# Attention on Trainium2: two of GpSimd's four additions of probabilities become adding DMAs, and GpSimd joins the narrow steps

## The chip, the cores and the metric

One core of one Trainium2 chip runs the whole program. The metric is device time in microseconds (us) from the start to the end of one execution. The core's engines run side by side and meet at semaphores: TensorE (matmuls, PE in the profile), VectorE (DVE), ScalarE (ACT), GpSimd (POOL), SyncE (SP, which issues the DMAs), and 16 DMA engines that carry out transfers.

## What is computed

A transformer block on x of 4 x 1024 x 512 with cross-attention to a context of the same shape and a routed feed-forward layer, in float32:

```python
x = x + _L0_xattn_ref(_layernorm(x, axis=-1), ctx_1024, ctx_1024, Wq, Wk, Wv, bv, Wo, bo)
x = x + _L0_ffn_ref(_layernorm(x, axis=-1), controller, f1, bias, f2)
...
scores = jnp.einsum('bhsd,bhtd->bhst', qh, kh) * scale
mask = jnp.triu(jnp.ones((Sq, Sq), dtype=bool), k=0).at[0, 0].set(False)
scores = jnp.where(mask, -jnp.inf, scores)
probs = jax.nn.softmax(scores, axis=-1)
out = jnp.einsum('bhst,bhtd->bhsd', probs, vh)
```

There are 16 heads of 32 columns. A query sees only earlier keys (query 0 sees key 0), so about half of the score blocks are never made. The change touches only the softmax's denominators: the sums of the exponentials over the keys.

## The kernel before, in words

Three stages follow one another: projections of queries, keys and values; attention; then the output projection, the routing and the experts. The attention stage, lines 1319 to 1339 for SyncE and the loops over `it` on the other engines, has 16 iterations (`NIT`): 4 batch entries times 4 groups of 4 heads (`HG`).

**Steps.** An iteration works through 12 steps (`STEPS`, line 944). A step k is a block of 128 keys against the queries of one half (512 queries) that may see them, for all four heads. Steps 0 to 3 belong to the first half, 4 to 11 to the second. Steps 5, 7, 9, 11 and 4 are 512 queries wide, step 6 is 384, step 8 is 256 and step 10 is 128 wide (`SPAN`); the narrow ones cover the last columns of the half. Exponentials are kept transposed, keys on the 128 partitions and queries along the row.

**The way of a step.** TensorE makes the scores (`score`, L1749) into a shared bank of its accumulator memory; ScalarE takes the exponential into a slot of `p_t` (`exponential`, L1638); GpSimd sets masked entries of diagonal blocks to zero (`mask`, L1366 and L1370; steps 0, 1, 2, 3, 4, 6, 8, 10); TensorE multiplies by the values (`values`, L1768), and sums the exponentials over the keys by a matmul with ones (`sums`, L1788). `p_t` has four slots (`SLOTS_P`), step k uses slot k % 4, so step k's exponential must wait until everything has read step k - 4. Scores and the chunks below go through six banks in a ring, in the order in which TensorE makes them (`place_next`, L1178); a matmul that comes to a bank again waits for what read it.

**Sums that GpSimd takes over.** In all iterations but the last, the wide steps 4, 5, 7, 9 and 11 are not summed on TensorE one by one. GpSimd adds their exponentials (`join`, L1385): 4 + 5 into `p_sum`, then 7, 9 and 11 into it, and TensorE sums `p_sum` once, after step 11. VectorE does a similar thing for steps 2 and 3 of the first half (`pair_up`, L1480, `p_pair`).

**Order.** TensorE works in six groups of two steps. In `full_width(it, g)` it makes the scores of the next group, and between them score chunks for the row maxima of the next iteration (`chunk`, L1729, reduced by VectorE at L1499 and L1502); then come the values and sums of the group. GpSimd's order is written out at L1394 to 1403: it goes through the diagonal steps, masks each, and behind the mask of steps 4, 6, 8 and 10 does the additions of steps 5, 7, 9 and 11. Each engine runs its own instructions in order, and a wait holds up all that stand behind it on that engine. SyncE issues all DMAs: at an iteration's start the loads of queries, keys and values for the iteration after the next (`load`, L1232), the stores of the output, and twice an iteration an 8 KB transfer of a row of negated maxima into the query tile (`place_row`, L1254).

**Semaphores that the change touches:** `exp_done`, `masked`, `joined` (GpSimd's additions), `step_done` (a step's tiles are no longer read by TensorE). ScalarE waits for `joined` before it writes over a slot that an addition reads (L1636), TensorE waits for it before it sums `p_sum` (L1784).

Of the kernel before, what the change touches and what calls it, by code (L numbers as in the profile page):

```python
# [12 lines left out]
P = 128  # L13
B, S, D = 4, 1024, 512
H, HD = 16, 32
HG = 4
# [919 lines left out]
def project_attend_route(nc, a, m, keep):  # L936
# [31 lines left out]
    MASK0 = {k: n for n, k in enumerate(DIAG)}  # L968
    MASKS = len(DIAG)

    JOINS = [5, 7, 9, 11]
    JOINS_AFTER = {4: [5], 6: [7], 8: [9], 10: [11]}
    BASE, LAST = 4, NS - 1
    JOINED = {BASE: 0, **{k: n for n, k in enumerate(JOINS)}}
    FIRST_SUM = {0: 0, 1: min(k for k in range(BASE, NS) if k not in JOINED or k == LAST)}

    INVERSIONS = {1: 1, 3: 0}
    PAIR = (2, 3)
# [29 lines left out]
    with ExitStack() as ctx:  # L1008
# [75 lines left out]
        t_hi = put("t_hi", [P, KD, CH], F32R, o_at)  # L1084
        t_lo = put("t_lo", [P, KD, CH], F32R, sum_at)
        p_pair = put("p_pair", [P, HG, SPAN[PAIR[1]][1]], F32, tried_at)
        bank = ctx.enter_context(nc.psum_tensor("p2_bank", [P, 8, 512], F32))
        SHARED, AHEAD_BANKS = 6, 3
        OB, DB = 6, 7
# [49 lines left out]
        masked = sem("masked")  # L1139
        joined = sem("joined")  # L1140
        paired = sem("paired")
        step_done = sem("step_done")
        values_done = sem("values_done")
        mx_filled = sem("mx_filled")
# [94 lines left out]
        with nc.Block() as block:  # L1239
# [107 lines left out]
            def _(pool):  # L1347
# [25 lines left out]
                def join(it, k):  # L1373
                    n, w = JOINED[k], SPAN[k][1]
                    if n == 0 and it > 0:
                        pool.wait_ge(step_done, it * NS)
                    pool.wait_ge(exp_done, it * UNIT0[NS] + UNIT0[k] + UNITS[k])
                    if n == 0:
                        pool.wait_ge(masked, it * MASKS + MASK0[BASE] + 1)
                    else:  # L1380
                        pool.wait_ge(joined, it * len(JOINS) + n)
                    if k in DIAG:
                        pool.wait_ge(masked, it * MASKS + MASK0[k] + 1)
                    first = pt[:, BASE % SLOTS_P] if n == 0 else p_sum[:, :, CH - w:CH]
                    pool.tensor_tensor(p_sum[:, :, CH - w:CH], first, pt[:, k % SLOTS_P, :, 0:w], ALU.add).then_inc(joined, 1)  # L1385

                def divide(it, half):
                    pool.wait_ge(spread, it * 2 + half + 1)
# [5 lines left out]
                for it in range(NIT):  # L1394
                    for k in DIAG:
                        mask(it, k)
                        if k in (1, 3) and it > 0:
                            divide(it - 1, 0 if k == 1 else 1)
                        if k == 8 and it == NIT - 1:
                            divide(it, 0)  # L1400
                        if it < NIT - 1:
                            for other in JOINS_AFTER.get(k, ()):
                                join(it, other)
                router.gpsimd_tiles(pool)
                divide(NIT - 1, 1)
                router.gpsimd(pool)
# [194 lines left out]
            def _(act):  # L1601
# [25 lines left out]
                def exponential(it, k, u):  # L1627
                    w, m = SPAN[k][1], TOGETHER[k]
                    n = it * UNIT0[NS] + UNIT0[k] + u
                    act.wait_ge(scored, n + 1)  # L1630
                    if it == 0 and k == 2 and u == 0:
                        act.wait_ge(k_stored, 32 * NCH)
                    if u == 0 and it * NS + k >= SLOTS_P:
                        act.wait_ge(step_done, it * NS + k - SLOTS_P + 1)
                        old = (it * NS + k - SLOTS_P) // NS, (k - SLOTS_P) % NS
                        if old[1] in JOINED and old[0] < NIT - 1:  # L1636
                            act.wait_ge(joined, old[0] * len(JOINS) + JOINED[old[1]] + 1)
                    act.activation(pt[:, k % SLOTS_P, u * m:(u + 1) * m, 0:w],  # L1638
                                   bank[:, RINGS["score", n][0], 0:m * w].rearrange("p (m w) -> p m w", m=m), ACT.Exp,
                                   scale=SCALE).then_inc(exp_done, 1)  # L1640
# [66 lines left out]
            def _(pe):  # L1707
# [46 lines left out]
                def values(it, k):  # L1754
# [8 lines left out]
                    for h in range(HG):  # L1763
                        if k in DIAG:
                            pe.wait_ge(masked, it * MASKS + MASK0[k] + 1)
                        else:
# [1 line left out]
                        mm = pe.matmul(bank[h * HD:(h + 1) * HD, OB, c0:c0 + w], vt[it % SLOTS][:, j, h * HD:(h + 1) * HD],  # L1768
                                  pt[:, k % SLOTS_P, h, 0:w], start=(k in (0, 4)), stop=(k in (3, NS - 1)),
                                  tile_position=(0, h * HD), skip_group_check=True)  # L1770
                    if k in JOINED and k != LAST and it < NIT - 1:
                        mm.then_inc(step_done, 1)
                    if k in (3, NS - 1):
                        mm.then_inc(values_done, 1)
# [1 line left out]
                def sums(it, k):  # L1776
                    c0, w = SPAN[k][0] - CH * STEPS[k][0], SPAN[k][1]
                    from_joined = k == LAST and it < NIT - 1
                    from_pair = k == PAIR[1] and it < NIT - 1
                    if k == PAIR[0] and it < NIT - 1:  # L1780
                        w -= SPAN[PAIR[1]][1]
                        pe.wait_ge(paired, it + 1)
# [1 line left out]
                        pe.wait_ge(joined, (it + 1) * len(JOINS))  # L1784
                    first_sum = k in (0, BASE) if it == NIT - 1 else k in FIRST_SUM.values()
                    for h in range(HG):
                        of = p_sum[:, h] if from_joined else p_pair[:, h] if from_pair else pt[:, k % SLOTS_P, h, 0:w]
                        mm = pe.matmul(bank[h * HD:(h + 1) * HD, DB, c0:c0 + w], ones[:], of,  # L1788
                                       start=first_sum, stop=(k in (3, NS - 1)),
                                       tile_position=(0, h * HD), skip_group_check=True)  # L1790
# [88 lines left out]
                for it in range(NIT):  # L1879
                    for g, group in enumerate(GROUPS):  # L1880
                        full_width(it, g)
                        for k in group:
                            values(it, k)
                            if (k == LAST or k not in JOINED) and k != PAIR[0] or it == NIT - 1:
                                if k == PAIR[1] and it < NIT - 1:
                                    sums(it, PAIR[0])
                                sums(it, k)
# [85 lines left out]
```

## Time and profile before

| | us |
|---|---|
| median of 3 runs | 1139.82 |
| lowest and highest run | 1137.43 and 1141.36 |
| the profiled execution | 1145.62 |
| its span, first to last instruction | 1143.8 |
| TensorE's mean granted clock in it | 0.989 of full speed |

All rows come from the one profiled execution, in us from its span's start. "busy" is time in which an engine has an instruction under way; a wait, a register or a DMA issue is not busy time. A row of instructions names engine, line of the kernel, operation and tiles as out<-in. DMA share is the mean busy share of the 16 DMA engines, so 1.00 is all of them. A float32 matmul of the program gives two records.

### The profile page before, as it was taken

The numbers are of one execution on the slowest core, as the hardware profiler recorded it, in microseconds if no ns is written. First come the engines' busy times: TensorE is split into PE (matmuls) and PEld (weight loads), VectorE is DVE, ScalarE is ACT, GpSimd is POOL, SyncE is SP. The second block draws the span as 40 slices with busy tenths as digits, with TensorE's granted clock in tenths as the row PEclk, the third lists the DMA queues.
The fourth block names the chain that finished last, engine by engine and source line by source line (L and its number), as shares of the span: only waits on it lengthen the run. The fifth ranks groups of instructions, "written<-read, shape, count | busy, mean of one in ns | idle before, by whom it ended". The sixth has DMA issues, their size and how long they took to land.

```text
span 1143.8 us, 27720 instructions
## 1 busy us (share of the span) xinstructions
PE 1092.8 (96%) x10784; PEld 762.2 (67%) x10784; DVE 879.0 (77%) x2229; ACT 600.0 (52%) x1100; POOL 527.9 (46%) x330
## 2 busy tenths in 40 slices
PE   7999999999899999999999999999999997888797
PEld 5788788888565556556656555565688886775454
DVE  6756766676588888888888888886588886668677
ACT  4222223222566666666666666677444435456675
POOL 1000000010478888887788887876466550000234
PEclk9999999999899999999999999999999999998999
DMA  8878896769745566665555566622499886652867
GB/s 290 302 261 280 307 351 231 246 235 295 193 99 119 117 135 149 149 148 112 117 120 118 130 148 149 149 78 75 156 329 301 288 292 201 199 167 58 271 193 251
DMA packets 167616, 223.35 MB, mean 195 GB/s; under 512 B 10688, under 2 KB 95168, under 8 KB 167488
## 3 DMA queue, kind: packets, MB, share of 16 engines
q1 hardware_dynamic: 167488, 221.62, 66.3%
q8 instruction: 84, 1.38, 0.5%
q14 instruction: 44, 0.36, 0.1%
HBM read 143.69 MB, written 77.63 MB: 193 GB/s over the span
## 4 chain that ended last, share of the span: by engine, by line
PE 80%; DVE 9%; DMA 4%; issue 4%; ACT 1%; SPq 1%; DVEq 0%; POOL 0%; ACTq 0%
PE p_bank L1729 12%; PE p_bank L1749 11%; PE p_bank L1768 10%; PE p_bank L1812 7%; PE p_bank L1813 7%; PE p_bank L1814 7%; PE p_bank L868 4%; PE p_bank L1788 4%; DVE tried L1499 3%; PE p_bank L390 2%; PE p_bank L353 2%; PE p_bank L351 2%; PE p_bank L844 2%; PE p_bank L352 2%; PE p_bank L880 2%
## 5 line engine op out<-in xcount | busy, mean ns | idle before, releaser
L1638 ACT ACTIVATE p_t<-p_bank 128x512 f32<-128x512 f32 (+1 forms) x608 | 305.8, 586 | 131.5 <-PE p_bank L1749 129.6
L1499 DVE CUSTOM_DVE_ANT_0 tried<-p_bank,ban 128x512 bf16<-128x512 f32 (+3 forms) x512 | 228.2, 485 | 70.4 <-PE p_bank L1729 70.3
L1729 PE MATMUL p_bank<-k_stack,q_stack 96*128 96x512 f32 (+3 forms) x768 | 235.8, 367 | 1.3 <-ACT p_t L1638 0.9
L1749 PE MATMUL p_bank<-q_stack,k_stack 97*128 97x512 f32 (+3 forms) x768 | 218.0, 355 | 7.1 <-DVE mx_e L1499 4.6
L1385 POOL TENSOR_TENSOR p_sum<-p_sum,p_t 128x2048 f32<-128x2048 f32 x45 | 207.0, 4600 | 3.8 <-ACT p_t L1638 3.8
L1729 PEld LDWEIGHTS p_bank<-k_stack,q_stack 96*128 96x128 f32 x768 | 136.6, 190 | 75.4 <-issue 33.5
L1502 DVE TENSOR_REDUCE mx_ab<-p_bank 128x1 f32<-128x512 f32 x256 | 163.7, 683 | 0.0
L1749 PEld LDWEIGHTS p_bank<-q_stack,k_stack 97*128 97x128 f32 x768 | 132.7, 191 | 37.7 <-DVE mx_e L1499 13.3
L1768 PE MATMUL p_bank<-p_t,v_tile 128*32 128x512 f32 (+3 forms) x1536 | 156.2, 493 | 0.9 <-POOL p_t L1366 0.9
L1370 POOL TENSOR_SCALAR_AFFINE_SELECT p_t<-p_t 128x512 f32<-128x512 f32 x112 | 71.7, 641 | 74.3 <-ACT p_t L1638 74.3
L1353 POOL MEMSET k_stack<- 1x4096 f32 x1 | 3.5, 3517 | 219.8 <-DVE c_lo L1567 219.8
L612 POOL TENSOR_TENSOR kept_o_sum<-kept_o_sum,kept_x_in 128x512 f32<-128x512 f32 x18 | 22.9, 1284 | 169.3 <-ACT kept_o_sum L702 169.2
L759 DVE STREAM_TRANSPOSE y_rows<-kept_wide 128x1024 f32<-128x1024 f32 x64 | 73.5, 1211 | 13.6 <-PE p_bank L880 13.4
L1768 PEld LDWEIGHTS p_bank<-p_t,v_tile 128*32 128x32 f32 x1536 | 40.0, 109 | 60.0 <-issue 42.9
L1385 POOL TENSOR_TENSOR p_sum<-p_t 128x2048 f32<-128x2048 f32 x15 | 69.0, 4603 | 21.5 <-ACT p_t L1638 21.5
L696 ACT COPY kept_wide<-p_bank 128x1024 f32<-128x1024 f32 x60 | 57.3, 1023 | 25.4 <-PE p_bank L868 23.3
L1788 PE MATMUL p_bank<-p_t,ones 128*32 128x128 f32 (+3 forms) x816 | 65.3, 392 | 0.0
L1392 POOL TENSOR_TENSOR o_n<-o_sb,r_sb 128x512 f32<-128x512 f32 x32 | 53.4, 1670 | 9.4 <-DVE r_sb L1470 9.4
L1812 PE MATMUL p_bank<-c_hi,w_hi 128*128 128x512 f32 x128 | 51.6, 403 | 6.2 <-DVE wk_lo L1516 6.2
L1668 ACT CAST q_hi_s<-p_bank 128x512 fp32r<-128x512 f32 x32 | 18.8, 586 | 70.6 <-PE p_bank L1814 70.6
L1570 DVE TENSOR_TENSOR q_lo_s<-p_bank,q_hi_s 128x512 fp32r<-128x512 f32 x32 | 22.0, 690 | 43.6 <-ACT q_hi_s L1668 43.6
L351 PE MATMUL p_bank<-wo_hi,o_hi 128*128 128x512 f32 x128 | 55.3, 432 | 0.0
(139 smaller groups left out, 2084.9 us busy)
## 6 DMA issues: line engine op xcount, KB each, us to landing
q_stack<-q_hi SPq DMA_DIRECT2D x64, 256.0 KB, 6.3
k_stack<-k_hi SPq DMA_DIRECT2D x30, 512.0 KB, 9.8
x_in<-in_x SPq DMA_DIRECT2D x8, 1024.0 KB, 9.7
x_t<-in_x_t SPq DMA_DIRECT2D x8, 1024.0 KB, 9.0
k_hi<-k_hi_s SPq DMA_DIRECT2D x8, 1024.0 KB, 5.5
k_lo<-k_lo_s SPq DMA_DIRECT2D x8, 1024.0 KB, 7.5
v_rows<-v_out SPq DMA_DIRECT2D x8, 1024.0 KB, 7.8
q_hi<-q_hi_s SPq DMA_DIRECT2D x8, 1024.0 KB, 4.2
```

The lines of the kernel that those rows point to most:

```text
L351: pe.matmul(bank[:, A + i % 2], oh, wo_hi[:, k], start=(k == 0), stop=False)
L1385: pool.tensor_tensor(p_sum[:, :, CH - w:CH], first, pt[:, k % SLOTS_P, :, 0:w], ALU.add).then_inc(joined, 1)
L1499: dve.tensor_tensor_reduce(scrap, got, ban0[:] if i == 0 else ban[:, CH - w:CH], 1.0, -3e38, ALU.add, ALU.max, to[:, col:col + 1]).then_in ...
L1502: dve.tensor_reduce(to[:, col:col + 1], got, AX.X, ALU.max).then_inc(mx_read, 1)
L1638: act.activation(pt[:, k % SLOTS_P, u * m:(u + 1) * m, 0:w], bank[:, RINGS["score", n][0], 0:m * w].rearrange("p (m w) -> p m w", m=m), AC ...
L1729: pe.matmul(bank[:, to, 0:w], qs[it % SLOTS][0:R, i * P // CH, h, i * P % CH:i * P % CH + P], ks[it % SLOTS][0:R, h, t0:t0 + w], start=Tru ...
L1749: mm = pe.matmul(bank[:, to, h % m * w:(h % m + 1) * w], ks[slot][0:R + 1, h, j * P:(j + 1) * P], qs[slot][0:R + 1, sh, h, CH - w:CH], sta ...
L1768: mm = pe.matmul(bank[h * HD:(h + 1) * HD, OB, c0:c0 + w], vt[it % SLOTS][:, j, h * HD:(h + 1) * HD], pt[:, k % SLOTS_P, h, 0:w], start=(k ...
L1788: mm = pe.matmul(bank[h * HD:(h + 1) * HD, DB, c0:c0 + w], ones[:], of, start=first_sum, stop=(k in (3, NS - 1)), tile_position=(0, h * HD ...
L1812: pe.matmul(out, lh, rh, start=(k == 0), stop=False)
L1813: pe.matmul(out, lh, rl, start=False, stop=False)
L1814: mm = pe.matmul(out, ll, rh, start=False, stop=(k == KD - 1))
```

## The change

The additions of steps 7 and 9 become DMAs that GpSimd issues: each adds the slot of `p_t` into `p_sum`, 128 partitions x 2048 float32 (1 MB), inside on-chip memory. The additions of steps 5 and 11 stay. New is a tile `p_narrow` of 256 columns: GpSimd adds step 8 to the last 256 columns of step 6, then step 10 to its last 128 columns. TensorE sums only the first 128 columns of step 6, nothing of step 8, and `p_narrow` in step 10's place. The last iteration is left as it was. New semaphores are `sent` (16 for each transfer that has landed) and `narrow_done`.

```diff
-    JOINS = [5, 7, 9, 11]
-    JOINS_AFTER = {4: [5], 6: [7], 8: [9], 10: [11]}
+    JOINS = [5, 11]
+    JOINS_AFTER = {4: [5], 10: [11]}
+    SENT = [7, 9]
+    SENT_AFTER = {6: 7, 8: 9}
+    NARROW = [8, 10]
+    NARROW_BASE = 6
...
+        p_narrow = put("p_narrow", [P, HG, SPAN[NARROW[0]][1]], F32, tried_at + HG * SPAN[PAIR[1]][1] * 4)
...
                     else:
                         pool.wait_ge(joined, it * len(JOINS) + n)
-                    if k in DIAG:
-                        pool.wait_ge(masked, it * MASKS + MASK0[k] + 1)
+                        pool.wait_ge(sent, (it + 1) * 16 * len(SENT))
...
+                def send(it, k):
+                    n = SENT.index(k)
+                    pool.wait_ge(exp_done, it * UNIT0[NS] + UNIT0[k] + UNITS[k])
+                    pool.wait_ge(joined, it * len(JOINS) + 1)
+                    pool.wait_ge(sent, (it * len(SENT) + n) * 16)
+                    pool.dma_start(p_sum[:].rearrange("p h s -> p (h s)"), pt[:, k % SLOTS_P].rearrange("p h s -> p (h s)"),
+                                   accum_op=ALU.add).then_inc(sent, 16)
+
+                def narrow_join(it, k):
+                    n, w = NARROW.index(k), SPAN[k][1]
+                    wide = SPAN[NARROW_BASE][1]
+                    pool.wait_ge(masked, it * MASKS + MASK0[k] + 1)
+                    if n == 0:
+                        if it > 0:
+                            pool.wait_ge(step_done, it * NS)
+                        first = pt[:, NARROW_BASE % SLOTS_P, :, wide - w:wide]
+                    else:
+                        pool.wait_ge(narrow_done, it * len(NARROW) + n)
+                        first = p_narrow[:, :, SPAN[NARROW[0]][1] - w:SPAN[NARROW[0]][1]]
+                    pool.tensor_tensor(p_narrow[:, :, SPAN[NARROW[0]][1] - w:SPAN[NARROW[0]][1]], first,
+                                       pt[:, k % SLOTS_P, :, 0:w], ALU.add).then_inc(narrow_done, 1)
...
                         if it < NIT - 1:
+                            if k in NARROW:
+                                narrow_join(it, k)
                             for other in JOINS_AFTER.get(k, ()):
                                 join(it, other)
+                            if k in SENT_AFTER:
+                                send(it, SENT_AFTER[k])
...
                         if old[1] in JOINED and old[0] < NIT - 1:
                             act.wait_ge(joined, old[0] * len(JOINS) + JOINED[old[1]] + 1)
+                        if old[1] in SENT and old[0] < NIT - 1:
+                            act.wait_ge(sent, (old[0] * len(SENT) + SENT.index(old[1]) + 1) * 16)
+                        if old[1] in (NARROW_BASE, *NARROW) and old[0] < NIT - 1:
+                            act.wait_ge(narrow_done, old[0] * len(NARROW) + NARROW.index(max(old[1], NARROW[0])) + 1)
...
+                    if k == NARROW_BASE and it < NIT - 1:
+                        w -= SPAN[NARROW[0]][1]
+                    if from_narrow:
+                        c0, w = SPAN[NARROW[0]][0] - CH * STEPS[k][0], SPAN[NARROW[0]][1]
+                        pe.wait_ge(narrow_done, (it + 1) * len(NARROW))
...
-                            if (k == LAST or k not in JOINED) and k != PAIR[0] or it == NIT - 1:
+                            if (k == LAST or k not in ADDED) and k not in (PAIR[0], NARROW[0]) or it == NIT - 1:
```

## Rows read from the trace of the kernel before

**Rows 1.** The page: busy time, share of the span and instructions of each engine.

```profile
PE 1092.8 (96%) x10784; PEld 762.2 (67%) x10784; DVE 879.0 (77%) x2229; ACT 600.0 (52%) x1100; POOL 527.9 (46%) x330
```

**Rows 2.** Windows: length; PE, PEld, DVE, ACT, POOL busy; PEclk; DMA share; GB/s.

```profile
491.81:524.48 32.67, 32.33 (x263) 19.24 (x259) 27.86 (x89) 21.83 (x44) 26.72 (x16) 1.00 0.57 130
496.30:508.30 12.00, 11.66 (x104) 7.02 (x100) 10.12 (x33) 9.30 (x19) 8.75 (x7) 1.00 1.02 220
508.30:514.10 5.80, 5.80 (x48) 2.91 (x40) 4.78 (x15) 3.45 (x7) 5.80 (x3) 1.00 1.08 266
514.10:524.48 10.38, 10.38 (x88) 6.75 (x88) 9.32 (x27) 5.46 (x10) 10.06 (x6) 1.00 0.01 4
```

**Rows 3.** Timeline of GpSimd: start, duration, engine, line, operation, tiles, [idle before].

```profile
503.12 4.59 POOL L1385 TENSOR_TENSOR p_sum<-p_t 128x2048 f32<-128x2048 f32 x1 [1.39 <-ACT p_t L1638]
507.67 0.63 POOL L1370 TENSOR_SCALAR_AFFINE_SELECT p_t<-p_t 128x512 f32<-128x512 f32 x1
508.27 4.61 POOL L1385 TENSOR_TENSOR p_sum<-p_sum,p_t 128x2048 f32<-128x2048 f32 x1
...
518.93 4.58 POOL L1385 TENSOR_TENSOR p_sum<-p_sum,p_t 128x2048 f32<-128x2048 f32 x1 [0.32 <-ACT p_t L1638]
```

**Rows 4.** Timeline of ScalarE: exponentials of steps 7, 8 and 9, 10 and 11.

```profile
505.76 2.10 ACT L1638 ACTIVATE p_t<-p_bank 128x512 f32<-128x512 f32 x4
...
509.79 1.57 ACT L1638 ACTIVATE p_t<-p_bank 128x512 f32<-128x512 f32 x3 [0.26 <-PE p_bank L1749]
...
515.45 2.10 ACT L1638 ACTIVATE p_t<-p_bank 128x512 f32<-128x512 f32 x4 [2.38 <-PE p_bank L1749]
518.25 0.60 ACT L1638 ACTIVATE p_t<-p_bank 128x512 f32<-128x512 f32 x1 [0.71 <-PE p_bank L1749]
```

**Rows 5.** Timeline of TensorE: score chunks, sums of step 10, sums of p_sum.

```profile
516.67 1.26 PE L1729 MATMUL p_bank<-k_stack,q_stack 96*128 96x512 f32 x5
...
523.40 0.40 PE L1788 MATMUL p_bank<-p_t,ones 128*32 128x128 f32 x8
...
524.48 1.04 PE L1788 MATMUL p_bank<-p_sum,ones 128*32 128x512 f32 x8
```

**Rows 6.** Groups of instructions by form: TensorE's sums (busy us, mean ns).

```profile
L1788 PE MATMUL p_bank<-p_t,ones 128*32 128x128 f32 x376 | 18.9, 273 | 0.0
L1788 PE MATMUL p_bank<-p_t,ones 128*32 128x384 f32 x136 | 14.1, 486 | 0.0
L1788 PE MATMUL p_bank<-p_t,ones 128*32 128x256 f32 x136 | 10.5, 379 | 0.0
```

**Rows 7.** DMA issues, us to landing; the 8 KB transfer at 494.5 and 509.6.

```profile
q_hi<-q_hi_s SPq DMA_DIRECT2D x8, 1024.0 KB, 4.2
wo_raw<-in_wo_t SPq DMA_DIRECT2D x1, 1024.0 KB, 6.0
...
L1257 SPq DMA_DIRECT2D q_stack<-m_row x1: 509/509/509, 494.5 to 494.5; - x1
DMA to landing us min/median/max: 1.8/1.8/1.8
...
L1257 SPq DMA_DIRECT2D q_stack<-m_row x1: 514/514/514, 509.6 to 509.6; - x1
DMA to landing us min/median/max: 6.3/6.3/6.3
```

**Rows 8.** Windows of 1 us around a gap on TensorE; TensorE's first matmul behind it.

```profile
298.00:299.00 1.00, 0.29 (x1) 0.03 (x1) 0.92 (x3) 0.00 (x0) 0.00 (x0) 1.00 0.83 290
299.00:300.00 1.00, 0.00 (x0) 0.00 (x0) 0.00 (x0) 0.00 (x0) 0.00 (x0) 1.00 0.08 21
...
301.00:302.00 1.00, 1.00 (x5) 0.90 (x4) 0.51 (x4) 0.63 (x2) 0.00 (x0) 0.50 0.82 234
...
307.00:308.00 1.00, 1.00 (x28) 0.58 (x20) 0.00 (x0) 0.20 (x1) 1.00 (x1) 1.00 1.01 205
...
300.28 0.80 PE L1749 MATMUL p_bank<-q_stack,k_stack 97*128 97x512 f32 x1 [1.99 <-DMA q_stack<-m_row]
```

More of the change, by code:

```diff
@@ L969, in project_attend_route @@
     MASKS = len(DIAG)
-    JOINS = [5, 7, 9, 11]
-    JOINS_AFTER = {4: [5], 6: [7], 8: [9], 10: [11]}
+    JOINS = [5, 11]
[4 more added lines that the diff above has]
+    NARROW_BASE = 6
     BASE, LAST = 4, NS - 1
     JOINED = {BASE: 0, **{k: n for n, k in enumerate(JOINS)}}
-    FIRST_SUM = {0: 0, 1: min(k for k in range(BASE, NS) if k not in JOINED or k == LAST)}
+    ADDED = set(JOINED) | set(SENT)
+    FIRST_SUM = {0: 0, 1: min(k for k in range(BASE, NS) if k not in ADDED or k == LAST)}
     INVERSIONS = {1: 1, 3: 0}
@@ L1141, in project_attend_route @@
         paired = sem("paired")
+        sent = sem("sent")
+        narrow_done = sem("narrow_done")
         step_done = sem("step_done")
@@ L1770, in values @@
                                   tile_position=(0, h * HD), skip_group_check=True)
-                    if k in JOINED and k != LAST and it < NIT - 1:
+                    if (k in ADDED and k != LAST or k == NARROW[0]) and it < NIT - 1:
                         mm.then_inc(step_done, 1)
@@ L1779, in sums @@
                     from_pair = k == PAIR[1] and it < NIT - 1
+                    from_narrow = k == NARROW[-1] and it < NIT - 1
+                    if k == NARROW_BASE and it < NIT - 1:
[3 more added lines that the diff above has]
+                        pe.wait_ge(narrow_done, (it + 1) * len(NARROW))
                     if k == PAIR[0] and it < NIT - 1:
@@ L1786, in sums @@
                     for h in range(HG):
-                        of = p_sum[:, h] if from_joined else p_pair[:, h] if from_pair else pt[:, k % SLOTS_P, h, 0:w]
+                        of = p_sum[:, h] if from_joined else p_pair[:, h] if from_pair else p_narrow[:, h] if from_narrow else pt[:, k % SLOTS_P, h, 0:w]
                         mm = pe.matmul(bank[h * HD:(h + 1) * HD, DB, c0:c0 + w], ones[:], of,
```

## Prediction, made before the result was known

> **What bounds the kernel now.** I read the busy shares first, then the windows of one iteration of the attention loop, then the timelines of GpSimd, ScalarE and TensorE in that iteration, and last the DMA issues. TensorE is busy in 96% of the span [rows 1]. In the iteration from 491.81 to 524.48 us it is busy for 32.33 of 32.67 us at full clock, VectorE for 27.86, GpSimd for 26.72, ScalarE for 21.83 [rows 2]. So an iteration is TensorE's work laid end to end; a change shortens it by removing TensorE work, or lengthens it by making TensorE wait. GpSimd's 82% costs nothing in itself as long as its four additions end before TensorE wants the sum.
>
> They do so narrowly. The fourth addition (step 11) starts at 518.93, when ScalarE has just finished step 11's last exponential (518.25 + 0.60), and takes 4.58 us, so it ends at 523.51 [rows 3, 4]. TensorE begins to read p_sum at 524.48 [rows 5]: 0.97 us later. That is the whole slack of the chain that the change rewrites.
>
> **What is removed.** TensorE's sums of steps 6, 8 and 10 are 384, 256 and 128 columns wide; they become 128 (the part of step 6 that no narrower step covers), none, and 256 (from p_narrow). A step is four heads, eight records. By the grouped rows, eight records cost 14.1/136 x 8 = 0.83 us at 384 columns, 10.5/136 x 8 = 0.62 at 256, 18.9/376 x 8 = 0.40 at 128 [rows 6]. Before 0.83 + 0.62 + 0.40 = 1.85, after 0.40 + 0.62 = 1.02: 0.83 us less in each of 15 iterations (the last one sums everything itself), 12.4 us in all. All of it lies after step 7's exponentials and before TensorE's read of p_sum, so TensorE would arrive there at 524.48 - 0.83 = 523.65.
>
> GpSimd loses two additions of 4.6 us and gains two narrow ones: 1024 elements per partition instead of 2048, about 2.3 us, and 512, about 1.2 us (both by proportion to the 4.6). Their cover is GpSimd's freed time; the second must end before step 10's sums, TensorE's next-to-last work on the group (523.40), and the first before step 10's exponential needs step 6's slot (515.45) [rows 4, 5]. Step 8's exponentials end by about 510.9 (two of the three from 509.79) [rows 4], so mask and first narrow addition end near 510.9 + 0.6 + 2.3 = 513.8. Both fit; cost nothing.
>
> **What is added: three waits in series.** The two transfers move 1 MB each and add into the same tile, and the code lets only one be in flight.
> 1. GpSimd issues step 7's transfer after the first addition and step 6's mask, at about 507.67 + 0.63 = 508.3; step 7's exponentials end at 505.76 + 2.10 = 507.86, so that is no later wait [rows 3, 4].
> 2. Step 11's exponentials now may not write slot 3 before that transfer has landed. They start at about 516 today (the first of the four from 515.45 is step 10's) [rows 4]. Before, the slot was free when GpSimd's second addition ended, 508.27 + 4.61 = 512.88 [rows 3].
> 3. GpSimd waits in its own queue for the first landing before it issues step 9's transfer; behind it stand step 10's mask, the second narrow addition and step 11's addition, which also waits for the second landing. TensorE waits for that addition.
>
> So TensorE's read of p_sum comes no earlier than 508.3 + D7 + D9 + 4.6, D being issue to landing of a transfer. It meets 523.65 only if D7 + D9 is at most 10.75 us.
>
> **The price of D.** No row shows an adding transfer or an issue from GpSimd. From below: a plain 1 MB transfer out of on-chip memory takes 4.2 us, an 8 KB one on idle engines 1.8 [rows 7]; so 2.4 us is the megabyte and 1.8 the rest. An addition must fetch two operands, p_t and p_sum, and at two such passes D is 1.8 + 4.8 = 6.6 us alone. The lower end, 4.2, assumes that the second fetch is free. From above: the one 1 MB load in this loop's time takes 6.0 [rows 7], which gives 4.2 us a pass and D = 10.2. I take 6.6, from the row with the same source memory.
>
> Step 7's transfer is not alone. The 16 DMA engines are full (share 1.02 to 1.08) from 496.3 to 514.1 with the loads for the iteration after next, then idle until the end (0.01) [rows 2]. An 8 KB transfer issued at 509.6 in this stretch takes 6.3 us, to 515.9, against 1.8 outside it [rows 7]. It shares a queue with the loads, so it doesn't show how two queues share; ends are D7 = 6.6 (loads give way) and 5.8 + 6.6 = 12.4 (all loads first). With equal turns 4.8 us of work take 9.6, D7 = 11.4, which I take. The Trainium skill (DMA: Bandwidth & Descriptors, Issuing engines are not separate DMA queues) says that transfers from GpSimd run on the same 16 engines and interleave with those from other queues; by that D7 is 11.4, with engines of their own it would be 6.6. Step 9's transfer finds idle engines: D9 = 6.6.
>
> **The sum.** 508.3 + 11.4 + 6.6 + 4.6 = 530.9, which is 6.4 us after today's 524.48; the removed columns are already in it, since TensorE waits. Fifteen iterations: 96 us. The profiled execution took 1145.6 us, 5.8 above the median of the runs, 1139.8; so 1242 for it, and for the median **1236 us**. The same Trainium skill page (Latency and other measured facts) has about 1 us to the first byte for GpSimd's transfers against about 0.6 for SyncE's; with that 0.4 twice in 15 iterations an estimate would be 1248.
>
> **The clock.** After an idle time of 1.99 us on TensorE, which ended at 300.28, the granted clock is 0.5 (1.2 GHz) until about 307 [rows 8]: some 6.8 us that do the work of 3.4. Here TensorE first stops near 516.9: the second of the five score chunks at 516.67 reuses the bank of step 11's first score (six shared banks), so it waits for that exponential, 519.7 + 0.6 = 520.3. That is 3.4 us idle; the 6.75 us of work left before p_sum then take about 10.2 and end at 530.5, still under the chain's 530.9. At my values the clock is free. If D7 is short and D9 long, TensorE's wait lies at p_sum instead, the slow clock falls into the next iteration's start, and each iteration pays 3.4 us more: at D7 = D9 = 6.6 the chain is later by 1.6 us, TensorE's wait is 2.45, and the price is 5.0 x 15 = 75 us, 1215. Both ways end close together. Without the clock it would be 24 us, 1164.
>
> **Rivals.**
> - *The transfers are quick.* If D7 + D9 stays under 10.75 us (5.4 each; 4.2 each is the plain row), nothing waits and the removed columns are all that is left: 1139.8 - 12.4 = 1127. For it: 4.2 is a measured time for a megabyte. Against it: full engines at the first issue, and a second operand. Chance 0.12.
> - *The adding rate is half of copying's.* With 9.6 us of work, D9 = 11.4 and D7 = 17.2 (5.8 us of loads shared equally, then alone): p_sum at 541.5, 17.0 us later, and TensorE, there by 526.1 + 10.2 = 536.3, waits 5.2 more with the slow clock behind it: 20.4 x 15 = 306, 1446. Nothing in the trace speaks for or against the rate. Chance 0.08.
> - *Waits and removed columns cancel:* D7 + D9 between 10.75 and some 13, too little idle time for the slow clock: about 1140 to 1160. Chance 0.08.
> - *The loads become the bound,* since two megabytes are added to engines that are full for 17.8 us of 32.67 [rows 2]. The idle 10.4 us take them, and the loads are for two iterations ahead. Chance 0.02, no more than 20 us.
>
> **How the numbers follow.** The forecast, a chain that TensorE waits for, has 0.70; its own range goes from 1164 to 1380, the upper end from D9 = 10.2 and D7 = 10.2 + 5.8 = 16.0: p_sum at 539.1, 14.6 us later, a second wait near 4 us with about 1.7 to 3.4 for the clock, some 240 us. The range 1145 to 1380 takes in most of the cancelling case and leaves out the quick and the half-rate cases, 0.20. Faster by over 0.3% (3.4 us, about what a measurement of this kernel can tell from no change): 0.13, the quick case and a little of the cancelling one. Within: 0.03. Slower: 0.84.
>
> **What would show it.** In the changed profile: step 7's transfer landing about 11 us after its issue and step 9's about 7; ScalarE's step-11 exponentials waiting on a DMA; a gap on GpSimd of several us before step 11's addition, which ends by TensorE's read of p_sum; an iteration of about 39 us; the granted clock at 0.5 in part of each. Right in size but wrong in place: no wait at step 11's exponentials and a longer one at p_sum. Wrong altogether: both landings in under 5.4 us, TensorE's iterations still without a gap, and 0.8 us shorter.

## The result, and the profile after

The change makes the kernel slower: 1270.18 us (median of 4 runs, 1268.97 to 1277.81) against 1138.62 for the kernel before in the same comparison, a ratio of 1.117 with an interval from 1.113 to 1.121. That is 131.6 us, where 96 were forecast. The profiled execution took 1269.72 us and its span is 1267.9, which is 124.1 more than the span of before.

The busy times answer to [rows 1].

```profile
PE 1125.7 (89%) x10664; PEld 774.7 (61%) x10664; DVE 881.7 (70%) x2229; ACT 602.4 (48%) x1100; POOL 473.2 (37%) x360
```

TensorE has 120 records fewer and is nevertheless busy for 32.9 us longer: part of its work now runs at the lower clock. GpSimd has 54.7 us less to do, and nothing is gained by that. One iteration in windows, from one read of p_sum to the next as in [rows 2] (length; PE, PEld, DVE, ACT, POOL busy; granted clock; DMA share; GB/s), and then the microseconds around TensorE's first stall:

```profile
539.07:579.84 40.77, 34.06 (x251) 19.68 (x251) 28.01 (x88) 21.90 (x44) 23.01 (x18) 0.92 0.71 156
...
565.00:566.00 1.00, 0.00 (x0) 0.00 (x0) 0.00 (x0) 0.00 (x0) 0.00 (x0) 0.92 0.78 163
566.00:567.00 1.00, 0.00 (x0) 0.00 (x0) 0.00 (x0) 0.00 (x0) 0.00 (x0) 0.50 0.22 46
...
572.00:573.00 1.00, 1.00 (x8) 0.00 (x0) 0.00 (x0) 0.00 (x0) 0.00 (x0) 0.67 1.26 262
573.00:574.00 1.00, 1.00 (x9) 0.87 (x6) 0.43 (x3) 0.31 (x1) 0.00 (x0) 1.00 0.98 205
```

The iteration takes 40.77 us instead of 32.67, so 8.10 more. TensorE is idle for 6.71 of them (0.34 before) and busy for 34.06 (32.33 before). The second difference is 1.73. With the removed 0.83 that makes 2.56 us that the same work takes longer, and from 566 to 572.7 the granted clock is 0.5 (1.2 GHz).

The chain stands on GpSimd's timeline (start, duration, engine, line, operation, tiles, [idle before]), as in [rows 3]; the first addition was at 503.12 there, so 47.26 is to be taken off for the time in before:

```profile
550.38 4.61 POOL L1392 TENSOR_TENSOR p_sum<-p_t 128x2048 f32<-128x2048 f32 x1 [1.39 <-ACT p_t L1675]
...
555.54 0.87 POOL L1399 DMA_DIRECT2D p_sum<-p_t  x1
558.22 0.62 POOL L1378 TENSOR_SCALAR_AFFINE_SELECT p_t<-p_t 128x512 f32<-128x512 f32 x1 [1.81 <-ACT p_t L1675]
558.92 2.38 POOL L1413 TENSOR_TENSOR p_narrow<-p_t 128x1024 f32<-128x1024 f32 x1
568.19 0.86 POOL L1399 DMA_DIRECT2D p_sum<-p_t  x1 [6.88 <-DMA p_sum<-p_t]
...
569.79 1.28 POOL L1413 TENSOR_TENSOR p_narrow<-p_narrow,p_t 128x512 f32<-128x512 f32 x1
575.24 4.54 POOL L1392 TENSOR_TENSOR p_sum<-p_sum,p_t 128x2048 f32<-128x2048 f32 x1 [4.17 <-DMA p_sum<-p_t]
```

GpSimd waits 6.88 us for the first landing and 4.17 for the second, and step 11's addition ends at 579.78. ScalarE's exponentials of step 11, as in [rows 4], wait for the first landing as well:

```profile
567.72 1.57 ACT L1675 ACTIVATE p_t<-p_bank 128x512 f32<-128x512 f32 x3 [4.83 <-DMA p_sum<-p_t]
```

And TensorE, as in [rows 5], waits twice: for that exponential before a bank can be used again, and at p_sum:

```profile
568.37 1.81 PE L1766 MATMUL p_bank<-k_stack,q_stack 96*128 96x512 f32 x4 [4.43 <-ACT p_t L1675]
...
576.43 0.61 PE L1831 MATMUL p_bank<-p_narrow,ones 128*32 128x256 f32 x8
576.87 1.04 PE L1805 MATMUL p_bank<-p_t,v_tile 128*32 128x512 f32 x8
579.84 1.06 PE L1831 MATMUL p_bank<-p_sum,ones 128*32 128x512 f32 x8 [1.93 <-POOL p_sum L1392]
```

The price of the transfers is read from the tile p_sum at their two issues, 555.54 and 568.19, and from the DMA queues in three stretches: 555.54 to 560.54, 560.54 to 567.64 and 568.3 to 575.1 (packets, MB, share of 16 engines; q1 carries what SyncE issued, q0 what GpSimd did):

```profile
DMA to landing us min/median/max: 12.1/12.1/12.1
...
DMA to landing us min/median/max: 6.9/6.9/6.9
```

```profile
q1 hardware_dynamic: 1419, 1.25, 110.9%
...
q0 software_dynamic: 144, 1.05, 71.3%
q1 hardware_dynamic: 227, 0.32, 13.3%
...
q0 software_dynamic: 144, 1.05, 74.9%
```

In the first 5 us after step 7's issue the engines are full with what SyncE had issued (the loads, and the stores of the output), and q0 has no packet at all. Then its megabyte goes, with packets of both queues in the same stretch. The row of iterations is even: step 7's transfer lands in 11.4 to 12.5 us in 13 of the 15, and in 7.8 in the last of them, for which SyncE has no loads left to issue; step 9's lands in 6.9 in the first ten. From the eleventh on step 9's takes 7.5 to 9.1 although next to nothing else is moved (144 packets of q0 and 3 of q1 around the one issued at 730.72); why, these runs don't show.

### The profile page after: what moved, and what is told of

Its sections match the earlier page's. It is cut to its first block, busy times and chain, and to the rows that moved or that the text cites. A ratio compares the mean times of both kernels' runs of the same rounds, so it can differ in the third digit from the quotient of the medians.

```text
span 1267.9 us, 27539 instructions
## 1 busy us (share of the span) xinstructions
PE 1125.7 (89%) x10664; PEld 774.7 (61%) x10664; DVE 881.7 (70%) x2229; ACT 602.4 (48%) x1100; POOL 473.2 (37%) x360
## 4 chain that ended last, share of the span: by engine, by line
PE 45%; DMA 26%; POOL 11%; DVE 7%; ACT 5%; issue 4%; SPq 1%; DVEq 0%; POOLq 0%; ACTq 0%
DMA p_sum<-p_t 21%; POOL p_sum L1392 10%; PE p_bank L1855 6%; PE p_bank L1857 6%; PE p_bank L1856 6%; ACT p_t L1675 4%; PE p_bank L868 3%; PE p_bank L351 2%; PE p_bank L353 2%; PE p_bank L352 2%; PE p_bank L390 2%; DVE tried L1532 2%; PE p_bank L1831 2%; PE p_bank L1766 2%; PE p_bank L819 2%
## 5 line engine op out<-in xcount | busy, mean ns | idle before, releaser
L1766 PE MATMUL p_bank<-k_stack,q_stack 96*128 96x512 f32 (+3 forms) x768 | 252.4, 388 | 63.3 <-ACT p_t L1675 62.5
L1766 PEld LDWEIGHTS p_bank<-k_stack,q_stack 96*128 96x128 f32 x768 | 145.3, 202 | 150.8 <-ACT p_t L1675 71.9
L1786 PE MATMUL p_bank<-q_stack,k_stack 97*128 97x512 f32 (+3 forms) x768 | 225.3, 365 | 7.0 <-DVE mx_e L1532 4.8
L1805 PE MATMUL p_bank<-p_t,v_tile 128*32 128x512 f32 (+3 forms) x1536 | 169.1, 538 | 1.0 <-POOL p_t L1374 1.0
L1786 PEld LDWEIGHTS p_bank<-q_stack,k_stack 97*128 97x128 f32 x768 | 137.9, 198 | 40.0 <-DVE mx_e L1532 13.1
L1378 POOL TENSOR_SCALAR_AFFINE_SELECT p_t<-p_t 128x512 f32<-128x512 f32 x112 | 75.6, 676 | 93.1 <-ACT p_t L1675 93.1
L1392 POOL TENSOR_TENSOR p_sum<-p_sum,p_t 128x2048 f32<-128x2048 f32 x15 | 68.1, 4539 | 68.4 <-DMA p_sum<-p_t 55.9
L1399 POOL DMA_DIRECT2D p_sum<-p_t x30 | 26.3, 875 | 98.4 <-DMA p_sum<-p_t 97.9
L715 ACT COPY disp_ring<-p_bank 128x1024 f32<-128x1024 f32 (+1 forms) x32 | 37.2, 1172 | 34.7 <-PE p_bank L819 34.1
L1855 PE MATMUL p_bank<-t_hi,w_hi 128*128 128x512 f32 x128 | 50.9, 397 | 1.4 <-issue 1.4
```

What stands on the lines that cost most here:

```text
L1378: pool.affine_select(part, part, [[0, HG], [1, P]], ALU.is_ge, 0.0, base=-1, channel_multiplier=-1).then_inc(masked, 1)
L1766: pe.matmul(bank[:, to, 0:w], qs[it % SLOTS][0:R, i * P // CH, h, i * P % CH:i * P % CH + P], ks[it % SLOTS][0:R, h, t0:t0 + w], start=Tru ...
L1786: mm = pe.matmul(bank[:, to, h % m * w:(h % m + 1) * w], ks[slot][0:R + 1, h, j * P:(j + 1) * P], qs[slot][0:R + 1, sh, h, CH - w:CH], sta ...
L1855: pe.matmul(out, lh, rh, start=(k == 0), stop=False)
```

## The experiments

The theory after the result: a chain of first landing, second issue, second landing and addition sets the end, and the first landing is long because loads already queued go first.

**Without the narrow additions.** TensorE sums steps 6, 8 and 10 itself again; the two transfers stay.

```diff
-                            if k in NARROW:
-                                narrow_join(it, k)
...
-                    if (k in ADDED and k != LAST or k == NARROW[0]) and it < NIT - 1:
+                    if k in ADDED and k != LAST and it < NIT - 1:
...
-                    if k == NARROW_BASE and it < NIT - 1:
-                        w -= SPAN[NARROW[0]][1]
```

> The changed kernel without its narrow additions: TensorE sums steps 6, 8 and 10 itself again. Theory (the chain of the two transfers sets the end of an iteration; TensorE waits 1.93 us at p_sum in the changed kernel): the 0.83 us of columns that come back fill part of that wait, the iteration stays at 40.8 us and the time at 1268 to 1273. Rival (the removed columns are a real saving in the changed kernel): 15 x 0.83 = 12 us more, about 1282.

Measured: 1263.68 us, ratio 1.108 (1.102 to 1.113). The change's own interval begins at 1.113, so the two just touch, and every time lies below the forecast and below the change's (1266.44 at most, against 1268.97 at least). The 0.83 us of columns are back on TensorE, and its wait at p_sum in the timeline becomes shorter, 1.35 instead of 1.93:

```profile
537.17 1.06 PE L1821 MATMUL p_bank<-p_sum,ones 128*32 128x512 f32 x8 [1.35 <-POOL p_sum L1392]
```

From an iteration's first addition to its read of p_sum the 15 iterations take 441.7 us in all, against 440.8 in the change. The 8.8 us by which the two profiled spans differ lie elsewhere: 4.4 behind two reads of p_sum in the change, where the lower clock followed, and 5.2 outside the loop, less that 0.9. So the removed columns bring nothing beside the transfers: they only lengthen a wait.

**The narrow additions without transfers.** All four wide additions are back on GpSimd, and the narrow ones stay there.

```diff
-    JOINS = [5, 11]
-    JOINS_AFTER = {4: [5], 10: [11]}
-    SENT = [7, 9]
-    SENT_AFTER = {6: 7, 8: 9}
+    JOINS = [5, 7, 9, 11]
+    JOINS_AFTER = {4: [5], 6: [7], 8: [9], 10: [11]}
+    SENT = []
+    SENT_AFTER = {}
...
```

> The other half alone: all four wide additions stay on GpSimd, and it makes the two narrow ones as well; no adding transfer. Theory: GpSimd has no room for them ahead of step 11's addition; 2.4 us behind step 8's mask and 1.3 behind step 10's put that addition's end at about 526.9 in the iteration that read p_sum at 524.48, so 2.4 us later in 15 iterations, 36 us, 1175; TensorE then idles about 3.2 us at p_sum, and if the slow clock follows each time, 3.4 us more each, 1226. Rival (the narrow additions fit, only the transfers hurt): 1139 - 12 = 1127.

Measured: 1202.61 us, ratio 1.055 (1.050 to 1.060), between the two forecasts. GpSimd has no gap left. In its timeline the first addition starts at 486.23 and the last ends at 510.05, 23.8 us later (20.4 before); TensorE waits for that:

```profile
486.23 4.61 POOL L1391 TENSOR_TENSOR p_sum<-p_t 128x2048 f32<-128x2048 f32 x1 [1.38 <-ACT p_t L1674]
...
505.51 4.54 POOL L1391 TENSOR_TENSOR p_sum<-p_sum,p_t 128x2048 f32<-128x2048 f32 x1
```

```profile
510.11 1.07 PE L1830 MATMUL p_bank<-p_sum,ones 128*32 128x512 f32 x8 [2.02 <-POOL p_sum L1391]
```

The wait is 2.02 us in nearly every iteration, yet the time from p_sum to the next first addition is 11.37 in some and 13.0 to 13.9 in others (11.35 before): soon after the read at 398.50 the granted clock falls to 0.5 (1.2 GHz) until about 406, after the one at 363.24 it stays at 1.00 (2.4 GHz).

**The narrow additions on VectorE.** As the last one, with the narrow additions moved into VectorE's order.

```diff
+    NARROW_AT = {4: 8, 5: 10}
...
-                    pool.wait_ge(masked, it * MASKS + MASK0[k] + 1)
+                    dve.wait_ge(masked, it * MASKS + MASK0[k] + 1)
...
-                    pool.tensor_tensor(p_narrow[:, :, SPAN[NARROW[0]][1] - w:SPAN[NARROW[0]][1]], first,
+                    dve.tensor_tensor(p_narrow[:, :, SPAN[NARROW[0]][1] - w:SPAN[NARROW[0]][1]], first,
...
```

> The kernel before with the narrow additions alone, and these on VectorE (behind its maxima of groups 3 and 4); the four wide additions stay on GpSimd, no adding transfer. Theory: VectorE idles about 1.5 us where the first belongs, 1.2 + 0.7 us fit into its 4.8 idle us of an iteration, step 11's addition is not moved, and TensorE's 0.83 us come through in 15 iterations: 1139 - 12 = 1127, 1126 to 1131. Rival (VectorE's maxima, which TensorE's chunks wait for, come later by the 1.9 us): no gain or a loss, 1139 to 1165.

Measured: 1240.42 us, ratio 1.086 (1.082 to 1.090). Neither forecast is right: the read of p_sum comes 27.4 to 28.5 us after the first addition instead of 21.2. The reason is in VectorE's timeline, and in GpSimd's at the same times:

```profile
509.06 5.54 DVE L1511 TENSOR_TENSOR p_narrow<-p_t 128x1024 f32<-128x1024 f32 x1 [0.44 <-POOL p_t L1379]
...
533.01 1.18 DVE L1497 TENSOR_TENSOR p_pair<-p_t 128x1024 f32<-128x1024 f32 x1
```

```profile
508.99 4.52 POOL L1392 TENSOR_TENSOR p_sum<-p_sum,p_t 128x2048 f32<-128x2048 f32 x1
...
520.07 5.12 POOL L1392 TENSOR_TENSOR p_sum<-p_sum,p_t 128x2048 f32<-128x2048 f32 x1 [4.05 <-ACT p_t L1675]
...
533.16 2.17 POOL L1407 TENSOR_TENSOR o_n<-o_sb,r_sb 128x512 f32<-128x512 f32 x1 [0.42 <-DVE r_sb L1487]
```

An addition of 128 x 1024 takes VectorE 5.54 us where GpSimd's addition began 0.07 us earlier: it ends at 514.60, 1.09 after GpSimd's at 513.51. It looks as if it had its turn only then. The same shape takes 1.18 where VectorE begins first: at 533.16, 0.15 us later, GpSimd starts an instruction with two inputs of its own, and that one takes 2.17 us, against 1.28 at 526.96 with no such neighbour. At 520.07 both began together; VectorE took 0.69 for 512 elements, and GpSimd's addition 0.54 more than the 4.58 of [rows 3]. The Trainium skill (GPSIMD Engine Reference, Specifications) says that GpSimd's interfaces to on-chip memory are shared with VectorE, with contention where a VectorE instruction has two inputs there; these rows agree with that. What waits next is TensorE, 3.96 us for VectorE, and its granted clock is 0.5 from there to about 522:

```profile
514.86 0.80 PE L1786 MATMUL p_bank<-q_stack,k_stack 97*128 97x512 f32 x1 [3.96 <-DVE mx_ab L1530]
```

**Few loads beside the transfers.** From iteration 3 on the loads are cut to a few columns.

```diff
+            few = it >= SLOTS
+            fetch_q(eng, it, 0, done, few)
+            fetch_k(eng, it, slice(0, 32) if few else slice(0, S), done)
...
+            n = 1 if few else ST
+            eng.dma_start(vt[it % SLOTS][:, 0:n], src[:, 0:n]).then_inc(loaded[it % SLOTS], 16)
```

> The changed kernel with the loads of iterations 3 to 15 cut to a small part of their columns (a 16th or less of each query, key and value tile; the rest of a tile keeps what an earlier iteration left, so later iterations compute with mixed data). Theory (step 7's transfer takes 12.1 us only because the loads share the DMA engines): its landing falls to the 6.9 us of step 9's, p_sum is ready at 508.3 + 6.9 + 0.5 + 6.9 + 0.2 + 4.5 = 527.3 on the scale of the iteration before, 2.9 us after 524.48; TensorE, there by 523.65, idles 3.7 us. Without the slow clock 1139 + 13 x 2.9 = about 1180; with it behind each such wait, 3.4 us more, about 1225. Rival (the transfers from GpSimd are slow in themselves, whatever else the engines do): landing stays near 12, time near 1270.

Measured: 1248.63 us, ratio 1.092 (1.086 to 1.097). The landings are near what the theory says, 7.1 to 8.1 us for step 7's behind the first iteration and 6.9 for step 9's in the first eight, and the read of p_sum comes 24.5 to 27.5 us after the first addition instead of 29.4. But the time is 24 us above the forecast of 1225. TensorE's timeline and the windows behind it show what the clock does:

```profile
566.88 1.06 PE L1833 MATMUL p_bank<-p_sum,ones 128*32 128x512 f32 x8 [3.56 <-POOL p_sum L1394]
```

```profile
567.00:568.00 1.00, 1.00 (x9) 0.16 (x7) 0.00 (x0) 0.00 (x0) 1.00 (x2) 1.00 0.00 0
568.00:569.00 1.00, 1.00 (x5) 1.00 (x6) 0.65 (x4) 0.72 (x2) 1.00 (x2) 0.54 0.00 0
...
574.00:575.00 1.00, 1.00 (x12) 0.34 (x8) 1.00 (x1) 0.00 (x0) 1.00 (x1) 0.55 0.27 44
575.00:576.00 1.00, 1.00 (x25) 0.49 (x15) 1.00 (x1) 0.00 (x0) 0.01 (x1) 1.00 0.20 33
```

TensorE now idles at p_sum, 3.6 to 5.6 us, and the clock of 0.5 (1.2 GHz) from 568 to 574.5 lies in work that nothing hides: from p_sum to the next first addition it takes 12.8 to 15.4 us instead of 11.35. The chain got 1.9 to 5 us shorter, and 1.5 to 4 of that went to the clock. Over the whole loop the chain is 50 us shorter than in the change, and the clock takes 29 of them. The forecast had the clock in it, with some 44 us in all, and it cost 34; what it missed is the chain, 71 us longer than before where 38 were expected. The first iteration still has full loads (30.8 us to the read), step 7's landing is not quite 6.9, and step 9's grows to 7.5 to 9.0 from the ninth on, as it does late in the change. In the change itself the first stall's slow clock is hidden by the wait at p_sum: 11.37 us to the next first addition in most iterations, as against 11.35 before.

**Which of the two transfers.** First the transfer of step 7 alone (steps 5, 9 and 11 are GpSimd's additions), then that of step 9 alone (steps 5, 7 and 11).

```diff
+    JOINS = [5, 9, 11]
+    JOINS_AFTER = {4: [5], 8: [9], 10: [11]}
+    SENT = [7]
+    SENT_AFTER = {6: 7}
```

> Step 7 goes by an adding transfer, step 9 is added by GpSimd again (behind the landing of step 7's). Theory (the first transfer, which shares the DMA engines with the loads and holds ScalarE and GpSimd, is nearly the whole loss; the second only takes the place of an addition that would stand there): landing near 12, GpSimd's addition of step 9, step 10's mask, its narrow addition and step 11's addition follow in a row, 4.6 + 0.6 + 1.3 + 4.5, p_sum read at about 531.5, about 7 us later than before, 15 x 7 = 105, time 1240 to 1255. Rival (two equal halves): half of the loss, 1205.

```diff
+    JOINS = [5, 7, 11]
+    JOINS_AFTER = {4: [5], 6: [7], 10: [11]}
+    SENT = [9]
+    SENT_AFTER = {8: 9}
...
```

> Step 9 goes by an adding transfer, step 7 is added by GpSimd as before. Theory: the transfer is issued behind the first narrow addition at about 516, on idle DMA engines, lands 6.9 us later at 522.9, step 11's addition ends at 527.6, p_sum is read 3.2 us later than before and TensorE idles 4 us there, so the slow clock follows and adds 2.5 to 3.4 us: 5.7 to 6.6 us in 15 iterations, 1225 to 1238. Without a price of the clock it would be 1187. Rival (two equal halves, as above): 1205.

Measured: 1246.9 us, ratio 1.091 (1.088 to 1.095), with landings of 12.0 in the median; and 1231.93, ratio 1.083 (1.079 to 1.087), with 7.0. Both lie inside their forecasts, and each alone costs most of the sum. With step 7 alone GpSimd's timeline shows why:

```profile
510.94 0.88 POOL L1399 DMA_DIRECT2D p_sum<-p_t  x1
...
523.67 4.53 POOL L1392 TENSOR_TENSOR p_sum<-p_sum,p_t 128x2048 f32<-128x2048 f32 x1 [7.10 <-DMA p_sum<-p_t]
528.16 0.63 POOL L1378 TENSOR_SCALAR_AFFINE_SELECT p_t<-p_t 128x512 f32<-128x512 f32 x1
528.87 1.28 POOL L1413 TENSOR_TENSOR p_narrow<-p_narrow,p_t 128x512 f32<-128x512 f32 x1
530.11 4.57 POOL L1392 TENSOR_TENSOR p_sum<-p_sum,p_t 128x2048 f32<-128x2048 f32 x1
```

Everything behind the landing stands in one queue, 11.0 us to 534.68, where the change needs 12.1 (567.64 to 579.78). So the second transfer adds only about 1 us to what the first has already made late. With step 9 alone the read of p_sum is about 24.4 us after the first addition in half of the iterations, 3.2 more than before, and up to 26.5 in the others, and TensorE's waits there, mostly 2.5 to 4.7 us, bring up to 4 us of slow clock after them.

**A copy in place of the addition.** The transfers overwrite p_sum, so the sums lack what stood there.

```diff
-                    pool.dma_start(p_sum[:].rearrange("p h s -> p (h s)"), pt[:, k % SLOTS_P].rearrange("p h s -> p (h s)"),
-                                   accum_op=ALU.add).then_inc(sent, 16)
+                    pool.dma_start(p_sum[:].rearrange("p h s -> p (h s)"), pt[:, k % SLOTS_P].rearrange("p h s -> p (h s)")).then_inc(sent, 16)
```

> The changed kernel with the two transfers copying instead of adding (the denominators then hold only part of the steps). Theory (a transfer's length is 2 us plus the time of its data, and adding moves the data twice because it fetches two operands): step 9's landing falls from 6.9 to about 4.5 us, step 7's from 12.1 to about 7, p_sum is read at about 525 on the scale of the iteration before (524.48), TensorE waits there 1.3 us without a slow clock, time about 1147. Rival (issue from GpSimd and landing take most of it, the adding costs nothing): landings of 6 to 7 and 11 to 12 us, time 1255 to 1270.

Measured: 1202.1 us, ratio 1.053 (1.050 to 1.056). Neither forecast is right. Step 9's landing is 4.5 to 4.7 us in most iterations, as expected, so the addition itself costs 2.3 of the 6.9. Step 7's, 9.1 to 11.3 and 10.3 in the iteration shown, is not the 7 that was expected: both kernels show the same delay over their undisturbed landing, 10.3 - 4.7 = 5.6 here and 12.1 - 6.9 = 5.2 in the change. So the delay doesn't grow with the transfer's own work, as equal turns would have it. From its issue at 533.62 to 538.62 the queues show SyncE's packets alone:

```profile
q1 hardware_dynamic: 1438, 1.27, 110.9%
```

That is also where the 55 us above the forecast of 1147 come from. The waits of all score chunks together, from the profile's page (busy us, mean ns, then TensorE's idle time before them):

```profile
L1765 PE MATMUL p_bank<-k_stack,q_stack 96*128 96x512 f32 (+3 forms) x768 | 249.2, 382 | 36.4 <-ACT p_t L1674 35.7
```

TensorE still waits for step 11's exponential, which waits for the first landing, but at p_sum it waits only 1.6 us in all iterations together, where the change has 32.3. It comes there late by itself: in the iteration shown after a stall of 2.71 us that ended at 544.70 and a granted clock of 0.5 (1.2 GHz) from there to about 550.3, so that the read is 26.2 us after the first addition instead of 21.2 before. Over the loop that is 61 us, the whole loss. In the change this path is hidden behind GpSimd's chain, by the 1.93 us that TensorE waits at p_sum.

**Transfers of 32 columns.** 32 of the 2048 columns are sent; waits, order and issues stay.

```diff
+                    pool.dma_start(p_sum[:, 0, 0:32], pt[:, k % SLOTS_P, 0, 0:32],
```

> The changed kernel with each transfer cut to 32 of its 2048 columns (the denominators then lack nearly all of steps 7 and 9), everything else as it is, the issues and waits too. Theory (only the length of the transfers costs; the additions taken from TensorE and GpSimd are worth what the rows before say): landings of 2 to 3 us beside the loads at most 4, nothing waits, TensorE's 0.83 us come through in 15 iterations, 1139 - 12 = 1127, 1125 to 1132. Rival (the way over GpSimd's queue, its issues of 0.9 us and its waits, costs something whatever is moved): 1139 or more.

Measured: 1132.43 us, ratio 0.993 (0.991 to 0.995): 0.7% faster than before, 8 us of the 12 that the removed columns promised, at the upper end of the forecast. So neither the issues nor the new waits cost much in themselves; the length of the transfers does. But the first transfer does not land within the 4 us that I gave it: it takes 6.7 to 7.5 in most iterations, where the second takes 2.1, so 16 KB stand some 5 us behind SyncE's transfers just as a megabyte does. GpSimd still waits 1.49 for it before the second issue:

```profile
509.07 0.87 POOL L1399 DMA_DIRECT2D p_sum<-p_t  x1 [1.49 <-DMA p_sum<-p_t]
```

This version leaves out almost all of two steps' sums, so it is the limit of what the idea could bring and no kernel to use.

**Loads issued after the first transfer.** The order in which the queues are fed is turned round: SyncE issues the loads behind the second row of maxima, from 1.85 us after step 7's transfer on.

```diff
-                    if it + 2 < NIT:
...
-                        load(sp, it + 2)
                         place_row(2 * it + 2)
+                    if it + 2 < NIT:
...
+                        load(sp, it + 2)
```

> The changed kernel with an iteration's loads issued late: behind the second 8 KB row, about 2 us after step 7's transfer instead of 13 us before it. In the changed kernel that transfer had no packet for its first 5 us, as long as the loads had work (all loads first, not equal turns). Theory A (the loads' queue goes first whenever it has work): step 7's transfer starts, is overtaken and lands only behind the loads, about 20 us or more; step 9's then finds idle engines and takes 7. Theory B (what was queued first goes first): step 7's lands in 7 to 9 us, step 9's, issued into the middle of the loads, waits for their end, 12 us or more. In both p_sum comes at about 540 on the scale of the iteration before and the time is near 1400. Theory C (equal turns, as the prediction had it): 9 to 12 us each, about 1310.

Measured: 1355.5 us, ratio 1.188 (1.183 to 1.193). The two landings (issues at 592.65 and 601.51), and the queues in the stretches 592.65 to 599.65, 601.51 to 607.65 and 607.65 to 614.65:

```profile
DMA to landing us min/median/max: 8.3/8.3/8.3
...
DMA to landing us min/median/max: 14.1/14.1/14.1
```

```profile
q0 software_dynamic: 128, 1.05, 85.9%
q1 hardware_dynamic: 4, 0.00, 0.1%
...
q1 hardware_dynamic: 467, 1.35, 105.0%
...
q0 software_dynamic: 143, 1.05, 72.0%
q1 hardware_dynamic: 215, 0.66, 28.9%
```

Now step 7's megabyte goes first, while SyncE's loads, issued from 594.50 on, get 4 packets in; and step 9's waits 6 us behind those loads. The bulk of what was queued first went first, whichever engine had issued it. It is no strict order: a load of queries issued at 600.75 landed after 16.4 us, at 617.15, while step 9's transfer, issued 0.76 us later, was down at 615.61. The total is below the roughly 1400 expected: the read of p_sum is 3.3 us later after the first addition than in the change (32.6 to 33.0 in most iterations), and some 3 us of slow clock follow it.

## Why the prediction came out as it did

The direction, the chain and its places were right, and 1270 us lies in the range given; the size was too small by a quarter. The step that failed is **the price of step 7's transfer by equal turns** (11.4 us taken, 12.1 measured, by another mechanism), and the hand-offs, 0.75 us an iteration, were missing from the sum.

- *The start.* Step 7's transfer was forecast at 508.3 on the scale of before; 555.54 - 47.26 is 508.28.
- *D7.* Taken as 11.4 from "equal turns" with the loads, it measured 12.1, close to the 12.4 of "all loads first", the end that I had only kept for the range. The experiment with the order turned round, with 8.3 and 14.1, and the empty q0 in the first 5 us show that the loads already queued go first, and a copy (delay 5.6 us) and 16 KB (some 5) wait as long for them as the adding megabyte (5.2), which equal turns would not give. The term was off by only 0.7 us, and that is luck: the 5.8 us of loads left and the transfer's own 4.8 us of work happen to be nearly alike. The Trainium skill (DMA: Bandwidth & Descriptors, Issuing engines are not separate DMA queues) says that such transfers run on the same 16 engines and interleave; the first half agrees, since few loads bring the landing to 7 or 8 us, and so do the 144 and 227 packets of the two queues after 560.54; for the stretch before, the measurement decides: for 5 us there was no packet of GpSimd's queue beside 1419 of SyncE's.
- *D9.* 6.6 was taken, from 1.8 and two passes of 2.4; it measured 6.9. The copy at 4.5 to 4.7 shows the second pass as 2.2 to 2.4. For the 0.3 above there is a row as well: GpSimd's transfer of 16 KB with nothing queued took 2.1 us, against the 1.8 of SyncE's 8 KB, though the two differ in shape. The Trainium skill (DMA: Bandwidth & Descriptors, Latency and other measured facts) has about 1 us to the first byte for GpSimd's transfers and about 0.6 for SyncE's; the difference of these two rows, 0.3, is near that. The half-rate rival (11.4) and the quick rival (under 5.4 each) are out.
- *Hand-offs.* None were in the sum. From the first landing to the next issue GpSimd needs 0.55 us (567.64 to 568.19), from the second to its addition 0.14, and TensorE begins 0.06 later: 0.75 in all.
- *The sum.* 0.7 + 0.3 + 0.75 - 0.06 is 1.7 us an iteration beyond the 6.4, and 8.1 is what the windows show. Fifteen times that is 122 us. Two iterations pay 3.2 and 1.3 more from p_sum to the next first addition, where the slow clock followed, so 126; the spans differ by 124.1, so some 2 us were gained outside the loop. The rest up to 131.6 is that the profiled execution of before lay 7.0 above its median here and that of after 0.5 below its own.
- *The clock.* TensorE's first stall came where it was said, at the bank of step 11's score (4.43 us, 3.4 forecast), the slow clock lies inside the chain, and TensorE was ready for p_sum at 577.91, 530.65 on the scale of before (530.5 forecast). That agreement is luck in part: the stall ended 0.8 us later than forecast, and the work behind it took 9.5 us instead of 10.2. Since the chain came later, the wait at p_sum is 1.93 and not 0.4. The run with few loads confirms the other half: with short first landings the wait lies at p_sum, and the clock takes back 1.5 to 4 us an iteration.
- *What was costed at nothing.* The removed columns and the narrow additions: without them the loop takes the same time within 1 us, and the whole is no slower than the change. The cover named for the narrow additions, GpSimd's freed time, was needed: without the transfers they cost 5.5%.

No run gave a version that computes everything and beats the kernel before. To get the 0.7% of the small transfers with the four wide additions left on GpSimd, 3.7 us of narrow additions would have to go somewhere: GpSimd has no room, and VectorE's were held up beside GpSimd's.

## What to carry to other kernels

An adding DMA inside on-chip memory is no free engine: in a chain its price is issue to landing plus the hand-off, here 7 us alone and 12 behind queued loads, against 4.6 for the addition that it replaces. Before moving work off an engine that is not the bound, look for the slack at which the result is read (0.97 us here), and at what stands queued on the DMA engines at the moment of issue; here, to cost it as if it all went first (12.4 us) came nearest. A stall of TensorE should be costed with the slow clock after it, unless another wait of the same chain hides it: here every wait of 3 us or more at p_sum cost 1.4 to 4 us more behind it.

## What the runs showed of the hardware beyond that

Loads queued earlier kept a transfer of another queue out for 5 us, whether it moved 16 KB or a megabyte, and the reverse order turned this round. An addition on VectorE took 5.54 instead of 1.18 us beside one on GpSimd that had begun first; the other way round GpSimd's instruction was the slower, 2.17 instead of 1.28. After waits of the same 2.02 us at p_sum the lower clock followed in some iterations and not in others (11.37 against 13.0 to 13.9 us to the next first addition). How the queues take turns where both have work, as from 560.54 on in the change, these runs leave open.
